# Picking experts one tile ahead instead of two, with a third home for similarities

**Trace summary.** One profiled execution on the slowest core, in us unless ns is written; L12 is line 12 of the kernel. 1 busy time (PEld: TensorE's weight loads), 2 busy tenths in 40 slices (PEclk: granted clock), 3 DMA queues, 4 the chain that ended last, 5 costly groups with the idle time before them and its releaser, 6 DMA issues.

```text
span 602.7 us, 18146 instructions
## 1 busy us (share of the span) xinstructions
PE 523.6 (87%) x7684; PEld 459.4 (76%) x7684; DVE 443.3 (74%) x1378; ACT 303.4 (50%) x721; POOL 176.0 (29%) x98
## 2 busy tenths in 40 slices
PE   6957799999999888899814485999999999999997
PEld 3846688888888767687713375898989899898987
DVE  1834588888888845655686678999999999999720
ACT  1439878888888762112602341454545454453320
POOL 0021354444444431132005000606060505143250
PEclk9977799999999999999965597899999999999989
DMA  8993000000000010000000000000000000000000
GB/s 302 377 412 124 2 1 2 2 2 1 1 2 1 1 37 1 0 2 1 2 2 0 2 1 2 3 13 3 12 4 12 3 12 4 12 2 13 11 3 19
DMA packets 8314, 21.16 MB, mean 35 GB/s; under 512 B 1341, under 2 KB 6589, under 8 KB 7721
## 3 DMA queue, kind: packets, MB, share of 16 engines
q1 hardware_dynamic: 7224, 18.33, 8.3%
q10 hardware_dynamic: 1008, 1.68, 0.7%
HBM read 18.82 MB, written 1.18 MB: 33 GB/s over the span
## 4 chain that ended last, share of the span: by engine, by line
PE 66%; DVE 18%; ACT 8%; POOL 4%; issue 3%; DMA 1%; SPq 0%; DVEq 0%; ACTq 0%; POOLq 0%
PE ps L632 12%; PE ps L586 12%; PE ps L330 7%; PE ps L387 6%; PE ps L568 5%; PE ps L353 4%; PE ps L616 3%; DVE act_h L1393 3%; PE ps L378 3%; PE ps L525 2%; DVE onehot_lo L1368 2%; PE ps L405 2%; PE ps L367 2%; DVE gated_hi L1383 2%; PE ps L401 2%
## 5 line engine op out<-in xcount | busy, mean ns | idle before, releaser
L1521 POOL TENSOR_TENSOR al<-act_h,ah 128x2048 f16<-128x2048 f32 x18 | 74.2, 4130 | 144.4 <-ACT ah L906 144.4
L632 PE MATMUL ps<-ah,tables 128*128 128x128 f16 x1152 | 104.1, 223 | 0.7 <-DVE hT L1399 0.7
L586 PE MATMUL ps<-xh,tables 128*128 128x128 f16 x1152 | 100.1, 221 | 3.0 <-ACT act_h L898 2.4
L632 PE MATMUL ps<-al,tables 128*128 128x128 f16 x576 | 101.0, 223 | 0.4 <-issue 0.4
L586 PE MATMUL ps<-xl,tables 128*128 128x128 f16 x576 | 98.5, 221 | 0.0
L586 PEld LDWEIGHTS ps<-xh,tables 128*128 128x128 f16 x1152 | 89.8, 99 | 5.0 <-ACT act_h L898 3.2
L632 PEld LDWEIGHTS ps<-ah,tables 128*128 128x128 f16 x1152 | 91.2, 100 | 2.3 <-issue 1.5
L898 ACT ACTIVATE act_h<-ps,hscale 128x512 f32<-128x512 f32 x72 | 49.2, 687 | 53.3 <-PE ps L586 45.0
L732 ACT ACTIVATE sm<-sm,nmax 108x108 f32<-108x108 f32 x176 | 65.2, 374 | 9.8 <-DVE nmax L1027 9.7
L906 ACT ACTIVATE ah<-act_h 128x2048 f16<-128x2048 f32 x18 | 34.4, 1911 | 71.0 <-DVE act_h L1393 71.0
L616 PE MATMUL ps<-gated_hi,onehot_lo 64*128 64x32 f16 x2304 | 34.2, 176 | 28.8 <-DVE act_h L1393 17.3
(11 more groups left out here) (167 smaller groups left out, 1025.1 us busy)
## 6 DMA issues: line engine op xcount, KB each, us to landing
tables<-in_down SPq DMA_DIRECT2D x1, 4096.0 KB, 28.4
tables<-in_up SPq DMA_DIRECT2D x1, 4096.0 KB, 36.5
xT<-in_x_t SPq DMA_DIRECT2D x6, 576.0 KB, 11.3
wq<-in_ffn_wq SPq DMA_DIRECT2D x1, 2048.0 KB, 23.6
out<-hT SPq DMA_DIRECT2D x9, 128.0 KB, 2.2
wq<-in_wq ACTq DMA_DIRECT2D x1, 1024.0 KB, 9.9
wo<-in_wo SPq DMA_DIRECT2D x1, 1024.0 KB, 18.2
tokw<-in_tok_w SPq DMA_DIRECT2D x6, 128.0 KB, 9.3
```

The costliest lines, as they stand in the source:

```text
L586: last = mm(ps[:, k % 2, i * 128:(i + 1) * 128], halves[:, k, part * WN + w0:part * WN + w0 + 128], x[:, f, ds(t * 128, 128)], start=f == ...
L632: last = mm(ps[:, 6 + f, 0:128], halves[:, WCH + 1 + c // HG, part * WN + w0:part * WN + w0 + 128], a[:, buf, c, :], start=c == 0 and n == ...
L1521: P.tensor_tensor(token_half(al[:, buf], half), token_half(act_h[:], half), token_half(ah[:, buf], half), ALU.subtract).then_inc(a_low, 1)
```

**Old kernel.**

| what | before |
|---|---|
| median of three runs | 607.13 us (602.65 to 608.0) |
| the profiled execution | 604.55 us, span 602.7 us |
| TensorE busy | 523.6 us (87%) |
| VectorE busy | 443.3 us (74%) |
| ScalarE busy | 303.4 us (50%) |
| GpSimd busy | 176.0 us (29%) |
| chain that ended last | PE 66%, DVE 18%, ACT 8%, POOL 4% |

**Computes.**

```
q = batch_norm(x @ w_q)                  # 2 x 8 heads x 128
sim = einsum(q, keys)                    # 16 x 64 scores per token
sx, ix = top_k(sim[0], 8); sy, iy = top_k(sim[1], 8)
scores, pk = top_k(sx[..., :, None] + sy[..., None, :], 8)   # 8 of 64, per head
indices = (ix * 64 + iy) picked by pk    # 64 of 4096 experts per token
h = gelu(x . down_embed[indices])
h = softmax(scores) * h
out = sum(h * up_embed[indices])
```

**Change tried.** The choice for tile t+1 is now made in the step of tile t. The top keys are split: the scores of t+2 stand before the one-hots of t+1, their places behind them; the search for the eight best sums stands between two products. Similarities have three homes in turn. The casts of the digits and of the gates' high halves move from VectorE to ScalarE. TensorE makes the transposition between parts of the down products, into another bank, and the up product is cut in other places among the gate rounds. The constants' row and the minus ones that multiply it get 128 rows, zero-filled by GpSimd.

```diff
-        minus_one = sb("minus_one", [2, 128], f32r, p2)
+        minus_one = sb("minus_one", [128, 128], f32r, p2)
...
-        const_row = sb("const_row", [2, NC2 * KEYS], f32r, p2)
+        const_row = sb("const_row", [128, NC2 * KEYS], f32r, p2)
...
+        spare = sb("spare", [128, WN], fp32, p2)
         keysT = tables[:, 2 * WCH + 1, :].rearrange("p (c k) -> p c k", k=KEYS)
         scaled_keys = tables[:, WCH, :].rearrange("p (c k) -> p c k", k=KEYS)
         def sims(t):
-            return tables[:, (WCH, 2 * WCH + 1)[t % 2], :].rearrange("p (c k) -> p c k", k=KEYS)
+            home = (tables[:, WCH, :], tables[:, 2 * WCH + 1, :], spare[:])[t % 3]
+            return home.rearrange("p (c k) -> p c k", k=KEYS)
...
-            def down_products(t, ks=range(NHG), picks=None):
+            def down_products(t, ks):
                 for k in ks:
-                    if k == 0 and picks is not None:
-                        pe.wait_ge(picks_copied, picks)
-                    if picks is not None or k > 1:
+                    if t or k > 1:
                         pe.wait_ge(gelu_ready, t * NHG + k - 1)
...
-            def transpose_picks(t, hidden, bank=0):
-                if bank == 0:
-                    pe.wait_ge(gelu_ready, hidden * NHG)
+            def transpose_picks(t):
+                if t:
+                    pe.wait_ge(acts_ready, t * 2 * NR)
+                else:
+                    pe.wait_ge(sim_copied, 3)
                 pe.wait_ge(gate_low, t + 1)
                 pe.wait_ge(digits_ready, t + 1)
                 for n in range(4):
                     for half in range(2):
-                        last = mm(ps[64 * half:64 * half + 64, bank, n * 64:(n + 1) * 64], digits[:, n, :],
+                        last = mm(ps[64 * half:64 * half + 64, 4, n * 64:(n + 1) * 64], digits[:, n, :],
                                   ident16[:, 64 * half:64 * half + 64], start=True, stop=True)
...
             similarities(1, 2)
+            similarities(2, 4)
             pe.wait_ge(down_low, WCH + 1)
             pe.wait_ge(up_low, WCH + 1)
             pe.wait_ge(ident16_ready, 1)
-            down_products(0)
+            down_products(0, range(0, 4))
+            transpose_picks(0)
+            down_products(0, range(4, NHG))
             pe.wait_ge(sim_copied, 1)
-            similarities(2, 4)
-            transpose_picks(0, 1)
+            similarities(3, 6)
             for r in range(NR):
                 gate_round(0, r, 0, first=True)
-            pe.wait_ge(acts_ready, 2 * NR)
-            similarities(3, 2)
-            transpose_picks(1, 1)
-            down_products(1, picks=2)
-            similarities(4, 4)
+            pe.wait_ge(acts_ready, 2 * NR - 2)
+            similarities(4, 2)
+            down_products(1, range(0, 2))
+            transpose_picks(1)
+            down_products(1, range(2, NHG))
             def expert_step(t, buf, first=False, more=True):
+                gate_round(t, 0, buf)
+                gate_round(t, 1, buf)
+                up_product(t - 1, 1 - buf, 0, 1, first)
+                gate_round(t, 2, buf)
+                up_product(t - 1, 1 - buf, 1, 2)
+                gate_round(t, 3, buf)
+                up_product(t - 1, 1 - buf, 2, NHG)
+                if t + 4 < NT:
+                    pe.wait_ge(acts_ready, t * 2 * NR + 6)
+                    similarities(t + 4, 2)
                 if more:
-                    gate_round(t, 0, buf)
-                    gate_round(t, 1, buf)
-                    up_product(t - 1, 1 - buf, 0, 2, first)
-                    gate_round(t, 2, buf)
-                    up_product(t - 1, 1 - buf, 2, 3)
-                    transpose_picks(t + 1, t + 1)
-                    gate_round(t, 3, buf)
-                    up_product(t - 1, 1 - buf, 3, NHG)
-                    if t + 4 < NT:
-                        pe.wait_ge(acts_ready, t * 2 * NR + 6)
-                        similarities(t + 4, 2)
-                    down_products(t + 1, picks=t + 2)
-                else:
-                    for r in range(NR):
-                        gate_round(t, r, buf)
-                    up_product(t - 1, 1 - buf, 0, NHG)
+                    down_products(t + 1, range(0, 1))
+                    transpose_picks(t + 1)
+                    down_products(t + 1, range(1, NHG))
...
             def copy_sims(t):
                 act.wait_ge(sim_ready, t + 1)
-                if t > 1:
-                    act.wait_ge(topi_ready, t - 1)
-                bank = {0: 6, 2: 4, 4: 4}.get(t, 2)
+                if t > 2:
+                    act.wait_ge(topi_ready, t - 2)
+                bank = {0: 6, 2: 4, 3: 6}.get(t, 2)
...
+            def high_gates(t):
+                act.wait_ge(gate_ready, t + 1)
+                if t:
+                    act.wait_ge(picks_tr, t)
+                A(digits[:, 2, :], gate[:], ACT.Copy).then_inc(gate_high, 1)
+            def expert_digits(t):
+                act.wait_ge(elohi_ready, t + 1)
+                A(digits[:, 0:2, :], e_lohi[:], ACT.Copy).then_inc(digits_ready, 1)
...
             copy_sims(0)
             copy_sims(1)
             tokens_r(2)
-            gelus(0, range(0, 2), first=True)
+            copy_sims(2)
+            tokens_r(3)
             exp_gates(0)
             call_gelu_table()
+            gelus(0, range(0, 2), first=True)
+            high_gates(0)
+            expert_digits(0)
+            copy_picks(0, first=True)
             gelus(0, range(2, NHG), first=True)
-            copy_sims(2)
-            copy_picks(0, first=True)
+            copy_sims(3)
+            tokens_r(4)
             high_parts(0, 0, 0, first=True)
             high_parts(0, 1, 0, first=True)
-            tokens_r(3)
-            copy_sims(3)
+            copy_sims(4)
+            tokens_r(5)
             exp_gates(1)
+            call_gelu_table()
+            high_gates(1)
+            expert_digits(1)
+            gelus(1, range(0, 1))
             copy_picks(1)
-            call_gelu_table()
-            gelus(1)
-            tokens_r(4)
-            copy_sims(4)
-            exp_gates(2)
-            tokens_r(5)
-            def expert_step(t, buf, first=False, scores=True, more=True):
+            gelus(1, range(1, NHG))
+            def expert_step(t, buf, first=False, more=True):
                 high_parts(t, 0, buf, first)
-                if scores:
-                    exp_gates(t + 2)
                 if more:
-                    copy_picks(t + 1)
+                    exp_gates(t + 1)
                 high_parts(t, 1, buf, first)
                 if more:
                     call_gelu_table()
-                    if t + 4 < NT:
-                        copy_sims(t + 4)
-                    gelus(t + 1)
-                    if t + 5 < NT:
-                        tokens_r(t + 5)
+                    high_gates(t + 1)
+                    expert_digits(t + 1)
+                if t + 4 < NT:
+                    copy_sims(t + 4)
+                if t + 5 < NT:
+                    tokens_r(t + 5)
+                if more:
+                    gelus(t + 1, range(0, 1))
+                    copy_picks(t + 1)
+                    gelus(t + 1, range(1, NHG))
...
-            def top_keys(t):
+            def top_scores(t):
                 dve.wait_ge(sim_copied, t + 1)
                 for c in range(NC2):
                     last = V.max(best_s[:, c, :], sims(t)[:, c, :])
                 last.then_inc(tops_ready, 1)
+            def top_places(t):
...
+            def pick_best(t):
+                dve.wait_ge(best_ready, t + 1)
                 for h in range(FH):
                     last = V.max_index(pick[:, h, :], best[:, h, :], comb[:, h].rearrange("p a b -> p (a b)"))
                 last.then_inc(pick_ready, 1)
+            def choose(t, first=False):
+                ix = top_i[:, t % 2, 0:FH, :]
+                iy = top_i[:, t % 2, FH:NC2, :]
                 dve.wait_ge(ex_ready, t + 1)
                 V.reduce_sum(zs[:], ex[:], AX.X).then_inc(zs_ready, 1)
...
-                dve.wait_ge(gate_ready, t + 1)
-                if not first:
-                    dve.wait_ge(picks_tr, t)
-                V.tensor_copy(digits[:, 2, :], gate[:]).then_inc(gate_high, 1)
                 dve.wait_ge(masked_ready, t + 1)
                 V.reduce_sum(key_i[:], mask_a[:], AX.X)
                 V.reduce_sum(key_j[:], mask_b[:], AX.X).then_inc(key_ready, 1)
                 dve.wait_ge(gate_high, t + 1)
+                if not first:
+                    dve.wait_ge(picks_tr, t)
                 V.tensor_tensor(digits[:, 3, :], gate[:], digits[:, 2, :], ALU.subtract).then_inc(gate_low, 1)
                 dve.wait_ge(key_ready, t + 1)
                 V.scalar_tensor_tensor(expert[:], key_i[:].rearrange("p h k -> p (h k)"), float(KEYS),
                                        key_j[:].rearrange("p h k -> p (h k)"), ALU.mult, ALU.add).then_inc(expert_ready, 1)
```

(131 more changed lines are left out.)

**Predicted.** TensorE was taken to set the pace mid expert stage, VectorE in later steps, and waiting for picks the lead-in. The sum was 607 - 27 + 11 - 1 = 590 us, between 579 and 602.

**After the run.** Change in run time: -4.2%.

| what | before | after |
|---|---|---|
| median of four runs | 606.5 us (602.65 to 608.0) | 580.51 us (580.31 to 580.99) |
| ratio, 95% interval | | 0.9582 (0.9536 to 0.9628) |
| the profiled execution | 604.55 us, span 602.7 us | 580.99 us, span 579.2 us |
| VectorE busy | 443.3 us | 442.2 us |
| start of tile 2's gate rounds | 401.2 us | 372.0 us |

A forecast was written before the change was run, and what follows sets the result against it.

The forecast's parts named there:

- Four terms: Lead-in 27 us less, steps with similarities 7 us more, later steps about 4 us more, tail about 1 us less.
- The lead-in: Before the full expert steps: an extra tile of picks leaves, 19 us, and tile 1's transposition comes some 8 us earlier.
- The zero-filled constants hardly matter: Constants' row and minus ones on zero-filled rows: claimed to hardly matter, given no term in the sum.
- Steps with similarities: Four expert steps where similarities are made: about 31.5 us each instead of 29.7, costing 7 us.
- Later steps: VectorE-bound expert steps after those with similarities: about 28.5 us instead of 26.9, costing about 4 us in all.
- The end: The kernel's tail: gains about 1 us.
- The way to slower: Choice, transposition, copy, one-hots and product form one serial loop; eight steps growing 4.5 us give about 616 us; slower: 0.05.

**Why the direction was right and the gain too small.**

The kernel became 4.2% faster (606.5 to 580.51 us, ratio 0.9582, interval 0.9536 to 0.9628) because VectorE, whose work stayed at 442 to 443 us, stands idle for 15.6 us less in the lead-in of the expert stage and has one tile of picks less to work out there, and because TensorE's similarities got shorter. Tile 2's gate rounds, with which the full steps begin, start at 372.0 us instead of 401.2. Four terms were forecast, and their sum, 17 us, was short of the span's 23.5 us; the measured time lies at the quick edge of the forecast's range (579 to 602 us).

- **The lead-in, forecast at 27 us, gave 29.2 us.** Tile 1's third gate round was to follow its transposition after about 14 us instead of 32.9; it does after 13.9. The transposition was to come 8 us earlier, and comes 10 us earlier. The mechanism is the forecast's: the tile of picks left the lead-in. But the forecast put 19 of the 27 us down to the picks' order alone, and the runs split it otherwise. In the kernel before, two exponentials stood behind copies of similarities that waited for TensorE, and VectorE waited 15.9 us for them; with only these two moved ahead, the kernel before took 595.04 instead of 603.84 us. With the constants' row on 128 zero-filled rows besides it took 589.02 us, and its gate rounds of tile 2 start 14.6 us earlier than before: about half of the 29.2 us needs no new order. The other 14.6 us belong to the new order, with the third home, the transposition's new place and the new cuts of the up product, none of which was tried alone. In the whole kernel this leaves 8 to 11 us (8.5 by the medians, 11 by the ratios 0.977 and 0.9582). The casts are no part of it: back on VectorE they left 579.44 us. That the term came so near is in part luck, since the 128 rows, which the forecast put at nothing, bring tile 2's gate rounds 5.9 us forward by themselves in the one profile taken.
- **"The zero-filled constants hardly matter" was wrong.** The forecast looked at the product alone, whose columns are the same. In the trace a block of similarities, from its first product to the one behind it, took 3.99 us with two rows (416.33 to 420.32 us) and 3.31 us with 128 (417.54 to 420.85). The 128 rows alone made the kernel before 7.7 us faster (3 to 12 by the interval), and taking them out of the changed kernel cost it 4.5 us by the medians (2.5 by the spans).
- **Steps with similarities, forecast at 31.5 us, take 30.0 us, against 29.8 before.** This term was to cost 7 us and cost 0.4 us in steps 2 to 4. The longer loop is there: with two rows a step takes 30.6 us, and the 128 rows take back 0.7 us of it. The other 0.9 us were an estimate of the loop that was too long.
- **Later steps, forecast to cost 4 us, cost 7.2 us.** They take 29.0 us each on the mean, not 28.5, and they took 26.6 us before, not 26.9. VectorE has more to do in them: with exponentials and rows as edited, but two tiles ahead, the same three steps take 80.2 us, against 86.9, because the old order had done that pick work by then. The forecast also missed a meeting of two engines: the choice now runs while GpSimd makes the second half's low parts, and a VectorE subtraction of 64 elements takes 2.79 us instead of 0.22, until GpSimd ends. With GpSimd's low parts mostly left out in tiles 5 to 7 the three steps took 80.5 us instead of 86.9, and the kernel 572.25 us. Such meetings aren't new, though. In step 6 of the kernel before, VectorE's one-hots meet GpSimd, and a pair of products that takes 2.36 us in step 5 takes 6.09. So the 26.9 us from which the forecast started held such a wait already. The meeting tells why the changed steps stand at 29 us; that they're longer than before is as much the work put off until then (VectorE is busy for 84.4 us of these three steps, 74.4 before).
- **The end, forecast to gain 1 us, gained 1.9 us** (30.4 us from tile 8's gate rounds instead of 32.3).
- **The way to slower, a serial loop that grows by 4.5 us in each of eight steps, did not come**: steps 2 to 7 stand at 28.7 to 30.3 us.

The sum by what was measured is 29.2 - 0.4 - 7.2 + 1.9 = 23.5 us of span; the medians differ by 26.0 us, since the profiled execution of before, 604.55 us, was quicker than its median of 606.5. In single profiles of kernels that are the same up to there, tile 2's gate rounds start up to 3.4 us apart, so the first term is known to about 3 us.

What stays open: what the 128 rows are worth in the changed kernel (2.5 us by the spans, of which 2.0 in steps 2 to 4, but 6.7 by the ratios); what the third home, the transposition's place and the cuts of the up product are worth, none of which was tried alone; and the 6.2 us for which VectorE still waits in the lead-in, since tile 1's exponential stands behind a copy of similarities in the changed kernel too.

**What to carry to other kernels.**

Where one engine has the same work before and after, count its idle time by stretch: here a small operation (an exponential of 0.26 us) that stood in its queue behind a copy waiting on another engine held VectorE for 11.1 us, and moving it and the next tile's exponential past those copies gave 8.8 us. Work done ahead of need is paid for in the lead-in and repaid only where the engine would have been idle; here a tile of picks put off brought tile 2 forward by 14.6 us and cost 8.7 us again in steps 2 to 7. A new order should be checked for which instructions now run side by side, as a wait inside an instruction shows in its length and not among the waits.

**What the runs showed of the hardware.**

**A product over two rows among products over 128 held up the weight loads.** TensorE's weight loads in a block of similarities, before and after (start, length, engine, line, operation, idle time before):

```profile
416.30 1.22 PEld L568 LDWEIGHTS ps<-keyw,xr 128*128 128x128 f32 x6
417.87 0.18 PEld L571 LDWEIGHTS ps<-const_row,minus_one 2*128 2x128 f32 x1 [0.35 <-issue]
418.30 1.22 PEld L568 LDWEIGHTS ps<-keyw,xr 128*128 128x128 f32 x6 [0.25 <-issue]
419.88 0.18 PEld L571 LDWEIGHTS ps<-const_row,minus_one 2*128 2x128 f32 x1 [0.36 <-issue]
420.31 0.10 PEld L586 LDWEIGHTS ps<-xh,tables 128*128 128x128 f16 x1 [0.25 <-issue]
```

```profile
417.51 1.22 PEld L569 LDWEIGHTS ps<-keyw,xr 128*128 128x128 f32 x6
418.77 0.19 PEld L572 LDWEIGHTS ps<-const_row,minus_one 128*128 128x128 f32 x1
419.00 1.33 PEld L569 LDWEIGHTS ps<-keyw,xr 128*128 128x128 f32 x6
420.38 0.19 PEld L572 LDWEIGHTS ps<-const_row,minus_one 128*128 128x128 f32 x1
420.84 0.10 PEld L585 LDWEIGHTS ps<-xh,tables 128*128 128x128 f16 x1 [0.28 <-issue]
```

The two-row load itself is as short (0.18 us) as the full one (0.19 us), but it waits 0.35 us, and the load behind it 0.25 us. With 128 rows these waits are gone but for the last, so 126 rows of zeros made the block 0.68 us shorter. In the steps of every kernel that ran, the block takes 3.98 to 4.03 us with two rows and 3.31 to 3.33 us with 128. The Trainium skill, TensorEngine Tiling (Array Packing), Key Properties, says that a change of the tiling mode drains TensorE; the waits on either side of the two-row product agree with that, though no run here shows which mode it had.

**A VectorE subtraction waited for GpSimd's to end**: 2.79 us while GpSimd worked, 0.22 us when it did not. The wait stands in the instruction's length and not among the waits. Products of VectorE that read one operand from PSUM, 0.74 us on the mean, ran beside GpSimd's other half without growing. The Trainium skill, SBUF — State Buffer, "SBUF: two separate sides", says that VectorE and GpSimd share a pair of ports which the first holds for a whole instruction, and that a VectorE operation with two SBUF inputs needs it against a GpSimd operation that reads SBUF. The trace agrees: the subtraction reads two SBUF tiles and ended 0.08 us after GpSimd's (450.07 and 449.99 us). So do a pair of one-hot products in step 6 of the kernel before, which read two SBUF tiles each and start while GpSimd works (2.36 us in step 5, 6.09 here):

```profile
530.66 6.09 DVE L1383 TENSOR_TENSOR gated_hi<-onehot_hi,picksT 128x2048 f16<-128x2048 f16 x2
```

```profile
530.20 4.33 POOL L1521 TENSOR_TENSOR al<-act_h,ah 128x2048 f16<-128x2048 f32 x1 [0.66 <-ACT ah L906]
```
